# The causal mask of layer 0's compressed attention: a bf16 product added in PSUM in place of selections on the probabilities

### What is the reference?

```python
B, S, D = 8, 512, 256          # x: (8, 512, 256)
HEADS, CF = 16, 4              # 16 heads of 16, four tokens to one compressed key
q, k, v = split(layernorm(x) @ Wqkv)
k, v = compress(k), compress(v)             # 512 -> 128 along time
k, v = concat([null_k, k]), concat([null_v, v])   # 129 keys
dots = einsum('bhid,bhjd->bhij', q, k) * d ** (-0.5)
mask = q_idx[:, None] < k_idx[None, :]      # k_idx = 3, 7, 11, ...; the null key is never masked
dots = where(mask, mask_value, dots)
out = einsum('bhij,bhjd->bhid', softmax(dots), v)
out = out @ W_out + b_out
out = fft(fft(out, axis=-1), axis=-2).real
x = x + out
x = x + L0_xattn(layernorm(x), ctx)         # each query sees its own two of 1024 keys ...
...                                         # L0 FFN, and layer 1
```

### What was edited?

A step matrix `later` (128 x 128: NEG where the column, a key, is greater than the row) and a group selector `quarter` (128 x 512: 1 where the query belongs to the group of the row) are made once in bf16. Their product is NEG times the number of groups that mark a key as future to a query: 0 or -1e30. In each round it is added to each of the four banks of `quad` by one product over all 128 rows of the array, after the product with `pick_max`. The 64 selections on `pt` and their semaphore go, and the values wait for the exponentials. GpSimd makes the two matrices in `pt` before the first `end_keys`, with two fills and three selections, and VectorE copies them to bf16 before the first maxima.

```diff
+        later = sb("later", [P, P], BF16)
+        quarter = sb("quarter", [P, S], BF16)
...
-            def mask(b, n):
-
-                for i in range(2):
-                    p = pt[:, n % 2, 2 * i:2 * i + 2, :]
-                    pool.wait_ge(pt_done.sem, pt_done.at(b, 2 * n + i + 1))
-                    pool.sem_inc(pool_passed.sem, 1)
-                    pool.affine_select(out=p, in_=p, pattern=[[0, 2], [1, S]], compare_op=ALU.is_ge, fill=0.0, base=1,
-                                       channel_multiplier=-CF).then_inc(masked.sem, 1)
+            def make_steps():
+
+                a, q = pt[:, 0, 0, 0:P], pt[:, 0, 1, :]
+                pool.memset(a, NEG).then_inc(step_made.sem, 1)
+                pool.memset(q, 1.0).then_inc(step_made.sem, 1)
+                pool.wait_ge(step_made.sem, 2)
+                pool.affine_select(out=a, in_=a, pattern=[[1, P]], compare_op=ALU.is_ge, fill=0.0, base=-1, channel_multiplier=-1)\
+                    .then_inc(step_made.sem, 1)
+                pool.affine_select(out=q, in_=q, pattern=[[1, S]], compare_op=ALU.is_ge, fill=0.0, base=1, channel_multiplier=-CF)\
+                    .then_inc(step_made.sem, 1)
+                pool.wait_ge(step_made.sem, 4)
+                pool.affine_select(out=q, in_=q, pattern=[[-1, S]], compare_op=ALU.is_ge, fill=0.0, base=CF - 2, channel_multiplier=CF)\
+                    .then_inc(step_made.sem, 1)
...
             root(1, 0, aggr, eps_done, rstd_done)
+            make_steps()
             end_keys(0)
             for b in range(B):
                 if b + 1 < B:
                     end_keys(b + 1)
-                mask(b, 0)
-                mask(b, 1)
                 if b + 2 < B:
                     root(b + 2, 0, aggr, eps_done, rstd_done)
                 if b:
                     add_bias(b - 1)
-                mask(b, 2)
                 if b >= 2:
                     root(b - 2, 1, aggr2, eps2_done, rstd2_done)
-                mask(b, 3)
...
             def exponentials(b, n):
 
+                if b == 0 and n < 1:
+                    act.wait_ge(step_kept.sem, 1)
...
                 else:
                     pe.wait_ge(ntop_copied.sem, ntop_copied.at(b, 1))
+                    pe.wait_ge(step_kept.sem, 1)
                 for r in range(4):
                     pe.matmul(quad[:, r, :], kpad[group(r), b % 2, f, e, 0:NC], qt[group(r), b % 2, f, :], start=True, stop=False)
                 for r in range(4):
-                    last = pe.matmul(quad[:, r, :], pick_max[group(r), n, :], ntop_t[group(r), :], start=False, stop=True)
+                    pe.matmul(quad[:, r, :], pick_max[group(r), n, :], ntop_t[group(r), :], start=False, stop=False)
+                for r in range(4):
+                    last = pe.matmul(quad[:, r, :], later[:, :], quarter[:, :], start=False, stop=True)
                     if r % 2:
                         last.then_inc(st_done.sem, 1)
...
             def values(b, n):
 
                 f, e = ROUNDS[n]
-                pe.wait_ge(masked.sem, masked.at(b, 2 * n + 2))
+                pe.wait_ge(pt_done.sem, pt_done.at(b, 2 * n + 2))
...
             shifts(1)
+            dve.wait_ge(step_made.sem, 5)
+            dve.tensor_copy(later[:, :], pt[:, 0, 0, 0:P])
+            dve.tensor_copy(quarter[:, :], pt[:, 0, 1, :]).then_inc(step_kept.sem, 1)
             for f in range(KT):
                 maxima(0, f, (0, 1, 2))
```

More of the change, by code:

```diff
@@ L312, in layer0_mixing @@
         shifted, p_last_done, p_moved, w_last_done = sem("shifted", 2), sem("p_last_done"), sem("p_moved"), sem("w_last_done")
-        st_done, pt_done, masked = sem("st_done", 8), sem("pt_done", 8), sem("masked", 8)
+        st_done, pt_done = sem("st_done", 8), sem("pt_done", 8)
+        step_made, step_kept = sem("step_made"), sem("step_kept")
         pv_done, nd_turned, nd_added = sem("pv_done", 4), sem("nd_turned", 4), sem("nd_added", KT)
```

### What does the profiler show before the change?

How to read it: one execution, slowest core, us unless ns; L and a number is a source line. 1 busy time by engine, 2 the same in 40 slices (tenths; PEclk the granted TensorE clock), 3 DMA queues, 4 the chain that set the end, 5 groups by cost and what they waited for, 6 DMA issues and landing times. The chain is left out here.

```text
span 750.1 us, 9292 instructions; the slowest of 8 cores (745.6 to 750.1 us)
## 1 busy us (share of the span) xinstructions
PE 568.5 (76%) x3351; PEld 293.8 (39%) x3356; DVE 485.4 (65%) x990; ACT 247.3 (33%) x414; POOL 253.1 (34%) x265
## 2 busy tenths in 40 slices
PE   4596988897788889898754477757647999574596
PEld 4334443544345354545233233224311323343364
DVE  2504667878668767776877588878664571553673
ACT  0202525243151515233430387751301344211020
POOL 0300416153170715243451477834100262301241
PEclk9786999899799989899785598878855999879698
DMA  6600202003020201001000471000394000000000
GB/s 207 180 34 2 67 1 85 2 1 123 0 85 1 85 1 43 16 1 57 0 1 0 102 250 32 1 0 1 76 137 40 1 1 1 1 0 0 1 0 29
DMA packets 19781, 31.28 MB, mean 42 GB/s; under 512 B 4293, under 2 KB 12942, under 8 KB 19606
## 3 DMA queue, kind: packets, MB, share of 16 engines
q1 hardware_dynamic: 19734, 30.68, 15.5%
HBM read 28.00 MB, written 2.90 MB: 41 GB/s over the span
## 5 line engine op out<-in xcount | busy, mean ns | idle before, releaser
L443 POOL TENSOR_SCALAR_AFFINE_SELECT pt<-pt 128x1024 f32<-128x1024 f32 x64 | 69.4, 1106 | 202.5 <-ACT pt L526 202.3
L526 ACT ACTIVATE pt<-psum 128x1024 f32<-128x1024 f32 x64 | 61.9, 1018 | 67.4 <-PE psum L673 67.4
L609 PE MATMUL psum<-wckv,xt 128*128 128x512 f32 x128 | 75.4, 732 | 0.8 <-ACT xt L498 0.8
L883 DVE TENSOR_REDUCE top<-psum 128x8 f32<-128x264 f32 (+1 forms) x64 | 50.2, 823 | 33.4 <-PE psum L646 33.3
L1826 POOL TENSOR_SCALAR_AFFINE_SELECT d_pt<-d_pt 128x128 f32<-128x128 f32 (+1 forms) x48 | 23.1, 487 | 88.3 <-ACT d_pt L1899 88.2
L671 PE MATMUL psum<-qt,kpad 32*128 32x512 f32 x256 | 40.8, 710 | 13.0 <-ACT pt L526 13.0
L609 PEld LDWEIGHTS psum<-wckv,xt 128*128 128x128 f32 x128 | 38.3, 316 | 26.3 <-issue 18.5
L641 PE MATMUL psum<-kpad,qt 32*128 32x258 f32 (+3 forms) x512 | 31.6, 362 | 21.3 <-DVE top L883 16.1
L2145 DVE TENSOR_REDUCE d_top<-psum 128x1 f32<-128x384 f32 (+3 forms) x44 | 27.4, 641 | 27.5 <-PE psum L1962 26.9
L1349 POOL TENSOR_TENSOR h<-up,gate 128x512 f32<-128x512 f32 x32 | 41.1, 1303 | 10.4 <-ACT up L1479 5.4
L1999 PE MATMUL psum<-d_pt,d_v 128*32 128x512 f32 (+3 forms) x128 | 43.5, 449 | 0.9 <-ACT d_nd L1856 0.5
(11 more groups left out here) (345 smaller groups left out, 1174.6 us busy)
## 6 DMA issues: line engine op xcount, KB each, us to landing
xin<-in_x SPq DMA_DIRECT2D x8, 512.0 KB, 6.2
ctx_t<-in_ctx_t SPq DMA_DIRECT2D x8, 512.0 KB, 4.7
xres<-in_x_mirrored SPq DMA_DIRECT2D x8, 512.0 KB, 3.9
parts_dram<-d_part SPq DMA_DIRECT2D x2, 768.0 KB, 7.5
d_qs<-parts_dram SPq DMA_DIRECT2D x12, 128.0 KB, 6.6
d_ks<-parts_dram SPq DMA_DIRECT2D x12, 128.0 KB, 7.2
rot<-in_rot SPq DMA_DIRECT2D x1, 1024.0 KB, 12.3
raw_weight<-in_l0f_down SPq DMA_DIRECT2D x1, 704.0 KB, 6.1
```

Source lines behind the costliest of these rows:

```text
L443: pool.affine_select(out=p, in_=p, pattern=[[0, 2], [1, S]], compare_op=ALU.is_ge, fill=0.0, base=1, channel_multiplier=-CF).then_inc(mask ...
L526: act.activation(pt[:, n % 2, 2 * i:2 * i + 2, :], quad[:, 2 * i:2 * i + 2, :], ACT.Exp, scale=D ** -0.5)\
L609: last = pe.matmul(KV[:, :], xt[:, k, i:i + CF * (NC - 1) + 1:CF], wckv[:, i, k, :], start=i == 0 and k == 0, stop=i == CF - 1 and k == KT ...
L883: last = dve.tensor_reduce(top[:, t, :, 2 * f:2 * f + 2], quad[:, :, OFF[t]:OFF[t] + 2 * nk].rearrange("p r (e k) -> p r e k", e=2), AX.X, ...
```

### How long did it take before?

| | |
|---|---|
| time, median of 3 runs | 752.28 us (750.14 to 796.84) |
| the profiled execution's own time | 751.84 us |
| its span, slowest core (all cores) | 750.1 us (745.6 to 750.1) |
| busy: PE, PEld, DVE | 568.5, 293.8, 485.4 us |
| busy: ACT, POOL | 247.3, 253.1 us |
| POOL, the selections on `pt` (x64) | 69.4 us |
| mean granted TensorE clock of the slowest core | 0.853 |

### What happened to the run time?

Change in run time: +0.94%.

The changed kernel takes 1.0094 times the time before (95% interval 1.007 to 1.0118), so about 7 us more than 752 us, 759 us. Two of its four runs, at 775.84 and 765.11 us, were disturbed and lift its median to 761.83 us; the ratio is that of the undisturbed ones. The profiled execution took 758.55 us.

A forecast was written before the change was run, and what follows sets the result against it. TensorE was taken to pace each batch's first half in layer 0 and alternate with VectorE's maxima in the second. 30.5 - 13.0 - 3.2 - 1.5 = about +13 us on 752.3 gave 765 us, between 755 and 775 us.

The forecast's parts named there:

- Price of a product: Layer-0 rounds: each of 128 added bf16 products costs TensorE 0.215 us, 0.86 us a round, 27.5 us in all.
- Half-clock rounds: First rounds of some batches, after the maxima: about four run at half the clock, adding 3 us.
- Idle time before the fourth round: TensorE's waits for exponentials, 13.0 us in all, shrink with rstd sooner and take in nearly 13.0 us of products.
- 1.5 us more in the last batch: Last batch, bound by the exponentials: about 1.5 us of the added products hide behind them.
- Selections nearly all off the path: GpSimd's 69 us of selections hardly delay the kernel; removing them saves TensorE's 3.2 us of waits.
- strongest way to less: Between the maxima: ScalarE and VectorE run ahead, products fill TensorE's gaps and keep its clock up; some 5 us left, 757 us.

### Why the prediction held, and where its sum was off

Forecast were 765 us, 13 us more than before, within 755 to 775 us; measured were 7 us more, 759 us. The range held; the sum was nearly twice too large, one of its premises was wrong, and it lacked a term.

**The main cause, outright.** Where the selections are gone, the 128 bf16 products cost 24 us; taking the 64 selections away is worth 17 us by itself; the 7 us are what is left. Four kernels on the two questions show it: with selections and without products (before) 752.3 us; with neither (the mask left out altogether), 735.8 us; with both, 761.2 us; with products alone (the change), 0.9% above before, 759 us. Products added to the kernel without selections cost 16.8 + 7.1 = 23.9 us; added to the kernel that keeps them, only 9.1 us. In the same way the selections are worth 16.8 us where there are no products, and about 2 us, which the intervals do not resolve, where there are. The two costs are not additive because they meet in the same idle time of TensorE and in the clock behind it: before its fourth round it idled 1.9 us with selections alone, 0.77 us with neither, 0.53 us with both, and not at all with products alone, and in the last three kernels the clock stayed up behind it. So it can't be said that the removal of the selections paid for the products: the products alone would have filled most of that idle time.

**Price of a product: right.** The prediction took 0.86 us a round of four, 27.5 us in all, from two products that follow one another by 0.43 us. With the product made twice the second four took 0.87 us more and the kernel 25.5 us more. From the kernel without any mask to the changed one, the four steps of batch 6 (from one round to the next, and from the fourth round to the transform) grew by 0.66, 0.97, 0.97 and 0.97 us, 3.57 us. In batches 0 to 5 the third step grew by 0.14 us only, since its 0.77 us of idle time was filled: 0.91 us of work, 3.51 us a batch.

**Half-clock rounds: too dear.** The prediction added 3 us for about four first rounds at half the clock. Behind the change, on the slowest core, only those of batches 3 and 7 began so, and only in the last did the new products themselves run so (1.89 us in place of 1.04 us): 0.9 us.

**Idle time before the fourth round: near in size, half right in reason.** The prediction let the products hide in all 13.0 us of TensorE's waits for the exponentials and in 1.5 us more in the last batch. These waits fell from 13.0 to 1.9 us; what stayed is all in the last batch (2.3 us before). The prediction gave this to rstd, made sooner once no selections stand ahead of it. With nothing changed but rstd ahead of the second round's selections, the idle time fell from 1.9 to 0.77 us in batches 2 to 5 and the kernel took 746.3 us, 6.3 us less: that path is real. But with the selections kept and the products added the idle time was 0.53 us: TensorE arriving later fills it nearly as well.

**Selections nearly all off the path: wrong.** The prediction read from TensorE's 3.2 us of waits for them that the selections cost little, beside the delay of rstd. Taking them out alone gave 16.8 us. Of these, 6.1 us stand before the fourth rounds of batches 1 to 5, 5.6 us behind them, and 3.0 us in the last batch. The seen wait is only the last of the three. A wait that an engine shows names the last link; that selections held rstd, rstd the shift, the shift ScalarE, ScalarE the exponentials, and those TensorE, stands in five different rows.

**The missing term: the clock.** This is the largest error of the sum. The prediction took in the idle time and nothing for what it did to the clock. Before, the clock fell to 1.2 GHz behind the idle time (2.2 us in batch 1, 1.9 us in batches 3 to 5), and the work from the fourth round to the transform took 3.46 to 3.93 us; at the full clock it takes 2.28 us. That is 1.19 + 1.18 + 1.58 + 1.65 = 5.6 us on the slowest core, 3.5 to 6.0 us over all eight, which the change gave back. In the last batch the second round ran at half the clock before and at the full clock after: its scores and values took 4.38 us before, and 3.3 us with 0.97 us of new products between them after, so 2.0 us more came back there. The prediction did name a kept clock as its strongest way to less, but in the gaps between the maxima; those gaps (2.2 us each) were still there afterwards. So idle time can be paid a second time in the work behind it: the granted clock was 0.57 to 0.65 behind 1.9 to 2.2 us of idle time in batches 1 and 3 to 5, and 1.00 behind 0.53 and 0.77 us. It was 1.00 in batch 2 as well, behind 1.93 us; which of these stretches lose their clock differs from core to core, and what decides it is not shown. By the Trainium skill, page "TensorE: Matmul & The Clock Gate", section "Part 1: The HAM clock gate", the array's clock has two levels, and activity releases the higher one. The trace agrees: both levels appear, and the stretch had its full-clock length in all 120 cases behind 0 to 0.77 us of idle time (batches 1 to 5, eight cores, the three changed kernels: products alone, both, neither), but only in 11 of 40 behind 1.9 to 2.2 us.

**The sum again.** The forecast's terms came to 12.8 us. To them come 0.7 us for the products (28.2 us for 27.5), 2.1 less for the half-clock rounds, 3.4 more since only 11.1 of the 14.5 us hid in waits, 7.6 less for the clock (5.6 and 2.0), and 1.0 more for a collision ahead of the last batch (below). That makes 8.2 us, beside the 7.1 us measured. Smaller shifts in the second halves of the batches, some up and some down, make up the difference and are not traced.

**Batch 6.** No batch is normalised beside it, so there was no idle time before its fourth round and it paid nearly in full: from its first round to that of batch 7 took 35.27 us before and 39.55 us after. 1.04 us of that came from behind the transform. The bias addition of GpSimd, no longer held by selections, now falls on VectorE's step that ends the maxima of batch 7. Timeline of the changed kernel:

```profile
363.64 2.34 POOL L438 TENSOR_TENSOR x<-x,x_bias 128x1024 f32<-128x1024 f32 x1
...
364.86 1.17 DVE L904 TENSOR_SCALAR ntop<-top 128x64 bf16<-128x64 f32 x1
...
366.35 0.61 PE L666 MATMUL psum<-ident,ntop 128*128 128x128 bf16 x4 [2.90 <-DVE ntop L906]
```

The same step takes 0.20 us elsewhere, and TensorE waited 2.90 us for it in place of 1.93 us. By the Trainium skill, page "SBUF — State Buffer", in its list of terms, VectorE and GpSimd share one pair of ports as an exclusive lock, and the loser blocks for the whole instruction; the trace agrees, with VectorE's step ending when GpSimd's addition does (366.03 and 365.98 us). The collision comes with the removal of the selections and not with the products: the step took 1.16 to 1.18 us once in each of the three kernels without selections (with the products, with them twice, and with neither), and never more than 0.20 us in the three that have them; the stretch behind the transform took 18.32 us without selections and products, too. That this overlap alone makes the 1.0 us was not tried by itself.

### What carries over to other kernels?

Where TensorE idles, look at its clock in the stretch behind the idle time too: what filled a gap of about 2 us returned 1.2 to 1.65 us more behind it in four of five batches, so an added product may cost much less than its own length, while where there was no gap, as in batch 6, the products cost all of theirs. Before trading an engine's work for TensorE's, take each half of the trade alone: here removing without adding gave 17 us, and merely making rstd ahead of one round's selections, with all else kept, gave 6 us, while the trade lost 7. The wait that a consumer shows for an engine is not that engine's cost; follow what else stands behind the same work in its order.

### What was not expected of the hardware?

Idle times of TensorE of 1.9 to 2.2 us before the fourth round were followed by a lower clock in four of five batches (granted clock 0.65 in batch 1, 0.57 and 0.63 in batches 3 to 5), and in the fifth, behind 1.93 us, they were not (1.00 in batch 2). Over all cores 29 of 40 such stretches were longer than at the full clock. Idle times of 0.53 and 0.77 us at the same place never came before a longer stretch, in 40 of 40 cases each.

In the last batch two kernels with the same first round, at half the clock (0.50), and the same 1.23 us of idle time behind it went on differently: with the products alone the second round had the full clock on seven of eight cores, with products and selections it began at half on all eight. What decided that is not shown.

Four products over all 128 rows lengthened a round by 0.66 us where full-height f32 products follow (round 1), and by 0.97 us where the value products, 32 columns wide, follow (rounds 2 to 4), while four of them behind four others take 0.87 us. A part of the price of changing from one form to the next may have moved with them; this was not tried by itself.
